# Second layer's query rows: stored part by part, loaded in two transfers of four heads

**Profiler page.** One profiled execution on the slowest core, in us unless ns is written; L12 is line 12 of the kernel. 1 busy time (PEld: TensorE's weight loads), 2 busy tenths in 40 slices (PEclk: granted clock), 3 DMA queues, 4 the chain that ended last, 5 costly groups with the idle time before them and its releaser, 6 DMA issues.

```text
span 762.6 us, 13260 instructions
## 1 busy us (share of the span) xinstructions
PE 666.5 (87%) x5227; PEld 403.8 (53%) x5227; DVE 486.8 (64%) x918; ACT 298.1 (39%) x404; POOL 177.3 (23%) x180
## 2 busy tenths in 40 slices
PE   4899798997888878998989899789989998989887
PEld 2454335643464564556546555556545655656555
DVE  5896458775876478766856687478746466535133
ACT  1104331641065525542554255425546642233301
POOL 3600004310243042322521143102401341401000
PEclk9999899999999999998997899988989999999999
DMA  6768535055515661655453535564141435221100
GB/s 177 257 197 220 105 92 171 2 165 176 182 58 180 190 185 48 205 170 157 138 185 117 160 96 168 174 174 139 57 146 58 154 88 164 88 85 60 43 28 15
DMA packets 63022, 100.53 MB, mean 132 GB/s; under 512 B 10464, under 2 KB 20704, under 8 KB 62960
## 3 DMA queue, kind: packets, MB, share of 16 engines
q1 hardware_dynamic: 62960, 99.68, 43.4%
HBM read 56.02 MB, written 42.86 MB: 130 GB/s over the span
## 4 chain that ended last, share of the span: by engine, by line
PE 52%; DVE 14%; DMA 13%; issue 11%; POOL 3%; ACT 3%; SPq 3%; POOLq 0%; DVEq 0%; ACTq 0%
PE pg L632 20%; PE pf L632 9%; PE pv L632 8%; PE mxp L632 8%; DVE mx L1089 5%; PE pa L632 3%; PE exq L632 3%; DMA Dc<-recips 2%; DMA mden<-in_mrow 2%; DMA QT<-orows 2%; ACT P L957 2%; DMA KT<-k_rows 1%; DMA k_rows<-xnf 1%; DMA QT<-q_rows 1%; DVE stat L1004 1%
## 5 line engine op out<-in xcount | busy, mean ns | idle before, releaser
L1089 DVE TENSOR_REDUCE mx<-mxp 128x4 f32<-128x1024 f32 x180 | 220.0, 1222 | 120.6 <-PE mxp L632 118.6
L957 ACT ACTIVATE P<-exq 128x1024 f32<-128x1024 f32 x188 | 192.4, 1024 | 162.3 <-PE exq L632 150.5
L632 PE MATMUL mxp<-KT,QT 26*128 26x256 f32 (+1 forms) x720 | 93.7, 338 | 46.1 <-issue 29.7
L632 PEld LDWEIGHTS mxp<-KT,QT 26*128 26x128 f32 (+1 forms) x720 | 57.2, 194 | 100.6 <-issue 51.7
L632 PE MATMUL pv<-P,V 128*16 128x256 f32 (+1 forms) x1536 | 101.8, 386 | 1.6 <-ACT P L957 1.3
L632 PE MATMUL exq<-QT,KT 28*128 28x256 f32 (+1 forms) x752 | 98.6, 341 | 2.0 <-ACT P L957 1.5
L632 PE MATMUL pg<-V,arena 128*128 128x512 bf16 (+1 forms) x288 | 72.3, 390 | 0.9 <-ACT wu L924 0.8
L632 PEld LDWEIGHTS exq<-QT,KT 28*128 28x128 f32 (+1 forms) x752 | 59.6, 194 | 24.2 <-issue 12.3
L1259 POOL TENSOR_TENSOR rstd<-rstd,mhalf 128x2 f32<-128x2 f32 x32 | 23.5, 736 | 201.2 <-DVE rstd L1011 200.8
L632 PEld LDWEIGHTS pv<-P,V 128*16 128x16 f32 (+1 forms) x1536 | 37.7, 101 | 42.7 <-issue 11.5
L632 PE MATMUL pg<-arena,wg 128*128 128x256 f32 (+1 forms) x180 | 52.6, 417 | 8.8 <-DVE arena L1224 6.5
(11 more groups left out here) (123 smaller groups left out, 872.6 us busy)
## 6 DMA issues: line engine op xcount, KB each, us to landing
QT<-q_rows SPq DMA_DIRECT2D x16, 1024.0 KB, 6.2
KT<-k_rows SPq DMA_DIRECT2D x16, 1024.0 KB, 5.8
q_rows<-qhl SPq DMA_DIRECT2D x48, 256.0 KB, 4.0
k_rows<-khl SPq DMA_DIRECT2D x48, 256.0 KB
outputs<-OG SPq DMA_DIRECT2D x48, 256.0 KB, 4.5
ctx<-in_ctx SPq DMA_DIRECT2D x16, 256.0 KB, 3.2
Oc<-outputs SPq DMA_DIRECT2D x16, 256.0 KB, 3.5
Dc<-recips SPq DMA_DIRECT2D x16, 256.0 KB, 3.4
```

The costliest lines, as they stand in the source:

```text
L632: return nc.tensor.matmul(o, l, r, start=start, stop=stop, skip_group_check=True)
L957: nc.scalar.activation(P[:, u % PR:u % PR + w, :].rearrange("p u t -> p (u t)"), exp_banks(i, p, k)[:, 512 * (u % 2):512 * (u % 2) + 512 * ...
L1089: nc.vector.tensor_reduce(mx[i][:, b, :, c:c + 5:4].rearrange("p s u -> p u s"), max_banks(i, p, k)[:, :].rearrange("p (u s t) -> p u s t" ...
```

**Old kernel.**

| what | value |
|---|---|
| time, median of 3 runs | 755.29 us (755.05 to 761.84) |
| profiled execution: own time / span | 764.42 us / 762.6 us |
| mean granted TensorE clock in it | 0.953 |
| TensorE matmul busy | 666.5 us, 87% |
| VectorE / ScalarE / GpSimd busy | 486.8 / 298.1 / 177.3 us |
| DMA packets' share of 16 engines | 43.4% |
| chain that ended last | PE 52%, DVE 14%, DMA 13%, issue 11% |

**Reference program.**

```python
x = x + tanh(g_xattn[0]) * cross_attention_16_heads(layernorm(x), ctx, mask)
x = x + tanh(g_ffn[0])   * top_k_tokens_gelu_mlp(layernorm(x))
x = x + tanh(g_xattn[1]) * attention_8_heads(layernorm(x), ctx, ctx)   # the second layer
x = x + tanh(g_ffn[1])   * lut_weight_silu_mlp(layernorm(x))

def attention_8_heads(q, k, v):
    qh, kh, vh = (a.reshape(b, 8, 16, 256) for a in (q, k, v))
    qk = einsum('bhdq,bhdl->bhql', qh, kh) * 1 / sqrt(16)
    return einsum('bhql,bhdl->bhdq', softmax(qk, axis=-1), vh).reshape(b, 128, 256)
```

**Patch.** The wait for both parts ahead of the three stores becomes a wait for the first, and the third store waits for the second part. The second layer's load of the query rows is split into blocks 0 and 1 and blocks 2 and 3, each with a semaphore of its own, and `max1` waits for the second at group 4.

```diff
@@ semaphores
+        q_rest_in_place = [sem(f"q_rest_in_place{s}") for s in range(2)]
@@ sync engine
                 elif name in ("storeq0", "storeq1"):
                     i, L = layer(name)
-                    sp.wait_ge(q_split[i], 2 * (p + 1))
+                    sp.wait_ge(q_split[i], 2 * p + 1)
                     if p >= 2:
                         sp.wait_ge(q_in_place[i][p % 2], 16 * (p // 2))
+                        if i == 1:
+                            sp.wait_ge(q_rest_in_place[p % 2], 16 * (p // 2))
                     for j, part in enumerate((0, 0, 1)):
+                        if part == 1:
+                            sp.wait_ge(q_split[i], 2 * (p + 1))
                         sp.dma_start(q_rows[i][p % 2][:, L.DH * j:L.DH * j + L.DH, :],
                                      f32(qhl[i][:, part, :])).then_inc(q_stored[i], 16)
...
                 elif name in ("loadq0", "loadq1"):
...
-                    sp.dma_start(f32(QT[i][p % 2][:, :, :]), q_rows[i][p % 2].rearrange("(b g) r n -> (g r) b n", b=4)).then_inc(q_in_place[i][p % 2], 16)
+                    rows_read = q_rows[i][p % 2].rearrange("(b g) r n -> (g r) b n", b=4)
+                    if i == 0:
+                        sp.dma_start(f32(QT[i][p % 2][:, :, :]), rows_read).then_inc(q_in_place[i][p % 2], 16)
+                    else:
+                        sp.dma_start(f32(QT[i][p % 2][:, 0:2, :]), rows_read[:, 0:2, :]).then_inc(q_in_place[i][p % 2], 16)
+                        sp.dma_start(f32(QT[i][p % 2][:, 2:4, :]), rows_read[:, 2:4, :]).then_inc(q_rest_in_place[p % 2], 16)
@@ tensor engine
             def rows_in_place(i, p, k):
                 if k == 0:
                     pe.wait_ge(k_in_place[i][p % 2], 16 * (p // 2 + 1))
                     pe.wait_ge(q_in_place[i][p % 2], 16 * (p // 2 + 1))
+                elif i == 1 and WIDE[1] * k == L1.U // 2:
+                    pe.wait_ge(q_rest_in_place[p % 2], 16 * (p // 2 + 1))
```

**Forecast.** The prediction took TensorE, busy 87% of the span in fixed order, and the query rows' uncovered DRAM round trip as the bound. Of up to 15 us saved it counted 10: 755.3 - 10 = 745 us, range 738 to 753.

**Effect.** New time over old: 0.9684, so faster.

The changed kernel takes 734.87 us (median; 731.61 to 736.93), the kernel before 757.26 us with the one more run made beside it. The ratio is 0.9684, 95% interval 0.9636 to 0.9732: 3.2% faster, about 24 us, where 10 us was predicted. Executions over 1.5% slower than the fastest of their kernel, all at a lower clock, are left out of every ratio but not out of the medians given for the experiments. The profiled execution took 733.5 us, its span is 731.7 us.

A forecast was written before the change was run, and what follows sets the result against it.

The forecast's parts named there:

- The waits are what the change removes: TensorE's idle time before the second layer's first scores, pairs 1 to 7: 15.4 us in all, nearly all of it going.
- A third of it comes back, so 10 us count: Of up to 15 us leaving TensorE, some returns as waits for VectorE's maxima, shift rows and other transfers; two thirds counted.
- The two legs: Query rows' DRAM round trip: last store and load issued about 1.3 us earlier; first half-load lands 1.3 to 1.8 us faster.
- 755.3 - 10 = 745: Whole kernel: the time before, 755.3 us, less the 10 us counted from shorter TensorE waits, gives 745 us.
- The clock as a risk only: Sync queue delays shift rows and gathers, order and held clock tuned to old arrivals: 759 us; slower by over 1%: 0.05.
- An added issue per pair and the split wait in the sync queue: Added cost in each pair: one more issue of 0.4 us on the sync queue and a split wait.

**Why the prediction was wrong.**

The direction and the place were right, the size was not: 745 us with a range of 738 to 753 was forecast, 734.87 measured. The main cause: the waits that the change removes were followed, in six of eight pairs, by matmuls at half clock, and that clock's part, about 13.5 us of 23, was missing from the sum. (A wait here is idle time of TensorE ahead of a pair's first second-layer scores, until its query rows have landed.)

- **The waits are what the change removes: right.** The prediction summed 15.4 us of TensorE idle time ahead of the second layer's first scores in pairs 1 to 7 and said that nearly all of it would go. It went in all seven pairs, and pair 0's wait fell from 3.67 to 1.89 us; idle time over the span fell by 14.2 us. One reading was a little off: the waits end 5.7 to 6.2 us behind their load, not 5.7 to 5.9 (pair 3: 6.2, pair 6: 6.1), which changes nothing in the sum.
- **A third of it comes back, so 10 us count: right in size.** Span times mean granted clock, about the time at full clock, fell from 723.1 to 713.7 us, by 9.4 us (by 12.4 us between the two traces). What came back is shown only in part. Waits for VectorE's maxima ahead of first-pass scores rose from 8.6 to 10.8 us, as the lists of TensorE's waits show (us in total, times, longest). Before:

```profile
PE mxp L632 <- DVE mx L1089: 8.6, 25, 1.8
```

After (line 642 is the helper that issues most matmuls, line 780 turns the maxima):

```profile
PE mxp L642 <- DVE mx L1101: 10.8, 30, 1.7
PE mxp L642 <- issue: 10.4, 5, 4.8
PE pg L642 <- DVE arena L1236: 9.0, 11, 1.4
PE pa L642 <- DMA gts<-in_gts: 8.8, 1, 8.8
PE pa L780 <- DVE V L1085: 7.0, 4, 2.5
```

- **The two legs: about right.** Estimated were 1.3 us from the stores and 1.3 to 1.8 us from the smaller load. In pair 5 the load was issued 7.2 us after the first part was made, in place of 9.0, and 512 KB landed in 4.5 us (median) where 4.4 was estimated. But the legs don't add up: with the stores alone split the kernel gained 2.9%, with the load alone halved 3.1%, with both 3.2%.
- **"755.3 - 10 = 745": the step that failed.** The sum priced a TensorE wait at its own length. In this kernel the eight waits cost nearly twice that: 19.1 us of idle time in the trace before, and 15.3 us more because the granted clock fell to half within 2 us of TensorE's resuming, in six of eight pairs. Of the measured 23 us of span (755.7 to 732.8, means) the clock makes about 13.5, and that is the larger part of the gain and the main reason for the miss; in the two traces 13.6 of 18.5 us of clock stood behind these waits. The kernel before with every load left as late as it was, but with hold matmuls (whose results nobody reads) run while TensorE waits, had no half clock behind these waits in its trace, a mean clock of 0.977 to 0.985 in place of about 0.957, and took 746.15 us beside 755.10 (ratio 0.9815, 0.9725 to 0.9905), though span times clock was 6 us more.
- **The clock as a risk only.** The prediction named the held clock as a way to end slower, 759 us. The page gave a mean clock of 0.953, that is some 36 us lost in a span of 762.6, and windows around the waits would have shown that 15.3 of them stood there. It was not looked at.
- **An added issue per pair and the split wait in the sync queue cost nothing visible** in the times. The first layer's stores, changed too, bring nothing: with them as before the kernel took 730.54 us, ratio 0.9635 (0.9571 to 0.9700).

The Trainium skill, "TensorE: Matmul & The Clock Gate", Part 1, says that the clock is gated by how busy TensorE has lately been and that activity releases it. The trace agrees: with matmuls whose results nobody reads run ahead of pair 5's scores the clock stayed at 1.00, where without them it fell to 0.50.

**What to carry to other kernels.**

Before pricing a wait of TensorE, look at the granted clock in short windows behind it: here a wait cost from nothing to nearly three times its own length more in slow matmuls (none behind 1.93 us, 6.8 us behind 2.38), and a change that makes it short, not zero, can win the whole of that. Span times mean granted clock tells, to about 1%, how much of a difference is clock and how much is work and waits. When two changes shorten the same wait, count the wait once: either of the two may bring nearly all of it.

**What the runs showed of the hardware.**

- The wait's length did not settle whether the half clock followed. In the trace before it followed waits of 3.67, 2.69, 2.51, 2.73, 2.46 and 1.50 us, and not those of 1.60 and 1.93 us; with the stores alone split it did not follow waits of 2.81 and 1.78 us, with the load alone halved it followed one of 1.52 us but not one of 2.69. With holds added in seven pairs, it followed pair 5's remaining 1.60 us and pair 6's 2.38 us. The stretches cost 1.7 to 5.1 us in the trace before, and 6.8 us behind that wait of 2.38 us. What decides between these was not tried.
- The spread between executions of one kernel goes largely with the clock: the fourteen executions of the kernel before beside the experiments ran from 751.85 to 772.76 us with mean clocks from 0.936 to 0.968, while span times clock stayed within 719.4 to 726.1 us.
